# Gates of a mixture of experts spread through DRAM and applied to pairs of experts behind the second layer

**Profiler page.** How to read it: one execution, slowest core, us unless ns; L and a number is a source line. 1 busy time by engine, 2 the same in 40 slices (tenths; PEclk the granted TensorE clock), 3 DMA queues, 4 the chain that set the end, 5 groups by cost and what they waited for, 6 DMA issues and landing times.

```text
span 1182.8 us, 51556 instructions
## 1 busy us (share of the span) xinstructions
PE 1073.1 (91%) x19964; PEld 787.1 (67%) x19964; DVE 915.2 (77%) x2215; ACT 710.0 (60%) x1489; POOL 628.9 (53%) x634
## 2 busy tenths in 40 slices
PE   5789999999999999999999999999998667999995
PEld 2567777777777777777777777777776544445442
DVE  7877888888888888888888888888888573665653
ACT  4745666666666666666666666666665242676663
POOL 5784666666656666666655555566665021023232
PEclk8999999999999999999999999999999777999997
DMA  7676777776767777777777777777777530000000
GB/s 178 158 194 145 173 167 174 174 181 164 164 165 164 176 174 170 174 174 174 176 174 175 172 165 169 172 176 173 171 172 171 115 67 2 1 10 18 9 13 22
DMA packets 121358, 164.53 MB, mean 139 GB/s; under 512 B 44272, under 2 KB 55536, under 8 KB 121328
## 3 DMA queue, kind: packets, MB, share of 16 engines
q1 hardware_dynamic: 121328, 164.15, 59.5%
HBM read 109.28 MB, written 21.23 MB: 110 GB/s over the span
## 4 chain that ended last, share of the span: by engine, by line
PE 72%; DVE 11%; issue 5%; DMA 4%; ACT 3%; POOL 2%; SPq 2%; DVEq 0%; ACTq 0%; POOLq 0%
PE ZB L622 24%; PE SPS L605 12%; PE SPS L606 10%; PE ZB L590 8%; DVE PTZ L912 4%; PE ZB L595 4%; DMA XTB<-xt_scratch 3%; PE ZB L630 3%; PE ZB L798 3%; DVE SSB L972 2%; PE SPS L790 2%; SPq L415 2%; PE ZB L782 1%; PE ZB L816 1%; PE SPS L755 1%
## 5 line engine op out<-in xcount | busy, mean ns | idle before, releaser
L972 DVE CUSTOM_DVE_ANT_0 SSB<-SPS,MASK 128x640 f32<-128x640 f32 (+7 forms) x512 | 371.8, 745 | 126.8 <-PE SPS L606 115.5
L605 PE MATMUL SPS<-KHP,QS 128*128 (+2 forms) x768 | 327.8, 432 | 33.6 <-DVE NM L972 28.2
L1285 ACT ACTIVATE PRL<-SSB,NM 128x640 f32<-128x640 f32 (+3 forms) x256 | 253.3, 989 | 146.4 <-DVE NM L972 145.8
L622 PE MATMUL ZB<-PTZ,VR 32*64 32x256 f32 (+2 forms) x16384 | 322.0, 295 | 20.8 <-DVE PTZ L912 18.9
L622 PEld LDWEIGHTS ZB<-PTZ,VR 32*64 32x64 f32 x16384 | 271.2, 131 | 68.4 <-issue 53.2
L606 PE MATMUL SPS<-KLP,QS 128*128 (+2 forms) x768 | 261.6, 348 | 0.0
L459 POOL TENSOR_TENSOR X<-X,OT 128x512 f32 (+1 forms) x64 | 81.8, 1278 | 335.1 <-ACT OT L1295 326.6
L912 DVE STREAM_TRANSPOSE PTZ<-PRL 128x640 f32<-128x640 f32 (+3 forms) x256 | 258.6, 1030 | 0.0
L1285 ACT ACTIVATE PRS<-SSB,NM 128x128 f32<-128x128 f32 (+3 forms) x256 | 142.5, 558 | 153.2 <-DVE NM L972 153.2
L605 PEld LDWEIGHTS SPS<-KHP,QS 128*128 128x128 f32 x768 | 145.9, 190 | 111.8 <-issue 48.7
L442 POOL TENSOR_TENSOR QS<-RAW,QS 64x512 fp32r<-64x512 f32 x128 | 165.2, 1291 | 10.3
(11 more groups left out here) (171 smaller groups left out, 1078.7 us busy)
## 6 DMA issues: line engine op xcount, KB each, us to landing
VR<-v_scratch SPq DMA_DIRECT2D x256, 256.0 KB, 5.6
KHP<-KHP SPq DMA_DIRECT2D x64, 256.0 KB, 3.5
KLP<-KLP SPq DMA_DIRECT2D x64, 256.0 KB, 4.3
v_scratch<-V SPq DMA_DIRECT2D x32, 512.0 KB, 7.6
RSB<-rcp_scratch SPq DMA_DIRECT2D x64, 256.0 KB
XTB<-xt_scratch SPq DMA_DIRECT2D x62, 256.0 KB, 3.2
WQK<-in_W_q SPq DMA_DIRECT2D x33, 64.0 KB
WQK<-in_W_k SPq DMA_DIRECT2D x33, 64.0 KB
```

The costliest lines, as they stand in the source:

```text
L605: pe.matmul(SP_[n % 2][:, c0:c0 + wc], q, kh[:, c0:c0 + wc], start=True, stop=False)
L622: last = pe.matmul(ZB[h * DH:(h + 1) * DH, i, kt * TR:QT * TR], VR[rows, j, kt, h * DH:(h + 1) * DH], turned_block(h, kt, j, rows), start= ...
L972: v.tensor_tensor_reduce(out=SSB[n % 2][:, 0:w], in0=SP_[n % 2][:, 0:w], in1=MASK[:, S - w:S], scale=1.0, scalar=BIG, op0=ALU.add, op1=ALU ...
L1285: act.activation(exps_of(n), SSB[n % 2][:, 0:w], ACT.Exp, bias=NM[:, col:col + 1], scale=-1.0, accum_out=L[:, col:col + 1]).then_inc(exp_d ...
```

**Starting point.**

- median of 3 runs: 1182.24 us (1182.16 to 1185.28)
- profiled execution, own time: 1184.51 us
- profiled execution, span: 1182.8 us
- chain of waits, share of the span: PE 72%, DVE 11%, issue 5%, DMA 4%

**Computes.**

```
x = x + attention(layernorm(x))        # 4 sequences of 1024 tokens, width 128, 16 heads
x = x + experts(layernorm(x))

def experts(y):                        # n tokens, E = 8 experts, K = 2, M = 64, hidden H // 2 = 128
    cont   = (sigmoid(y @ enc_W + enc_b)) @ s2c_W + s2c_b
    logits = tanh(cont @ rW1 + rb1) @ rW2 + rb2
    probs  = softmax(logits); topw, topi = top_k(probs, 2); w = topw / topw.sum(-1)
    gates  = (one_hot(topi, E) * w[..., None]).sum(1)
    h = relu(einsum('nm,emh->enh', cont, We1) + be1)
    expert_out  = einsum('enh,ehm->enm', h, We2) + be2
    output_flat = einsum('enm,ne->nm', expert_out, gates)
    decoded = sigmoid(sigmoid(output_flat @ c2s_W + c2s_b) @ dec_W + dec_b)
    return layernorm(decoded) * ln_g + ln_b
```

**Modification.** The gates are transposed in blocks of 32 by VectorE, written to DRAM (one DMA) and read back onto all partitions (two DMAs, 512 KB each), with even experts on the lower 64 partitions and odd ones on the upper. The hidden layers go unmultiplied into the second layer; each pair of experts has a result in PSUM of its own, and VectorE adds the bias and multiplies by the gate in one instruction. GpSimd sums the four pairs. TensorE's transposes of the gates, the eight spreading products, the two bias products, ScalarE's copies of gates and output and VectorE's low half go away. The orders of all engines inside a chunk are new: ScalarE copies the next tokens (`turn_of`) ahead of the square root, VectorE takes the output's statistics ahead of the gate chain (`gates_2`).

```diff
 SP
+            def spread_gates(c, par):
+                sp.wait_ge(f_gt, c + 1)
+                sp.dma_start(gate_dram[par].rearrange("e (t i c) -> i (e t) c", t=TC, c=TR), GT).then_inc(f_written, DMA)
+                sp.wait_ge(f_written, c * DMA + DMA)
+                for h in range(2):
+                    sp.dma_start(GATES[par][h * M:(h + 1) * M],
+                                 gate_dram[par].rearrange("(p h) n -> h p n", h=2)[h].partition_broadcast(M)).then_inc(f_spread, DMA)
+            def chunk(c, par, first, last):
+                if not last:
+                    if not first:
+                        sp.wait_ge(f_og, c * 4)
+                    spread_gates(c + 1, 1 - par)
+                if not first:
+                    store(c - 1)
 GpSimd
+            def sum_pairs(c):
+                for i in (1, 2):
+                    gp.wait_ge(f_og, c * 4 + i + 1)
+                    gp.tensor_tensor(OG[0], OG[0], OG[i], ALU.add).then_inc(f_pairs, 1)
+                gp.wait_ge(f_og, c * 4 + 4)
+                gp.tensor_tensor(O, OG[0], OG[3], ALU.add).then_inc(f_o, 1)
 TensorE
         def pe_experts(pe, c, p):
-            pe.wait_ge(f_gh, c * E + 2 * p + 2)
-            for e in (2 * p, 2 * p + 1):
-                last = pe.matmul(Z[(e % 2) * M:(e % 2 + 1) * M, :], W2[:, e, :], GH[e % 4], start=(p == 0), stop=(e == E - 1))
+            pe.wait_ge(f_relu, c * E + 2 * p + 2)
+            wait(pe, f_og, c * 4 + (0, -2, -1, 1)[p])
+            for h in range(2):
+                last = pe.matmul(WB[p][h * M:(h + 1) * M, :], W2[:, 2 * p + h, :], H[(2 * p + h) % 4], start=True, stop=True)
 TensorE, order of a chunk, after
+  hidden 0, 1; encode c+1; hidden 2; experts 0; hidden 3; c2s c-1, 0; hidden 4; cont c+1; c2s c-1, 1;
+  experts 1; hidden 5; router c+1; hidden 6; decode c-1; logits c+1; experts 2; hidden 7; norm_turn c+2; experts 3
 VectorE
-            v.tensor_tensor(GH[e % 4], H[e % 2], GB[e % 2], ALU.mult).then_inc(f_gh, 1)
+        def dve_gate(v, c, par, p):
+            v.wait_ge(f_w2, c * 4 + p + 1)
+            if p == 0:
+                v.wait_ge(f_spread, c * (2 * DMA) + 2 * DMA)
+                wait(v, f_o, c)
+            v.scalar_tensor_tensor(OG[p], WB[p], BE2[:, p:p + 1], GATES[par][:, p, :], ALU.add, ALU.mult).then_inc(f_og, 1)
 VectorE, order of a chunk, after
+  low c+1; gate 0, 1; decoded c-1; gates_1 c+1; gate 2; out_stats c-1; gates_2 c+1; gate 3; out_norm c-1
 ScalarE
-                if first:
-                    f_deviations(act, 1)
-                else:
-                    out_deviation(c - 1)
                 if not last:
                     turn_of(c + 2)
-                experts(c)
+                if not first:
+                    out_deviation(c - 1)
```

More of the change, by code:

```diff
@@ L48 @@
 EPS = 1e-5
-GSTEPS = 14
+GSTEPS = 15
 DMA = 16
@@ L67, in build_program @@
         v_dram = nc.dram_tensor("v_scratch", (2, P, S), F32, kind="Internal").ap()
+        gate_dram = nc.dram_tensor("gate_scratch", (2, E, CH), F32, kind="Internal").ap()
         rcp_dram = nc.dram_tensor("rcp_scratch", (2, 2, P // TR * TC, TR), F32, kind="Internal").ap()
@@ L153, in build_program @@
         RW2, RB2, BE1 = BV[:, 8:16], BV[:, 16:24], BV[:, 24:32]
-        C2SB, BE2 = BV[:, 32:34], BV[:, 64:128]
+        C2SB, BE2 = BV[:, 32:34], BV[:, 64:64 + E // 2]
         WE1 = WF[:, 0:S].rearrange("p (e h) -> p e h", e=E)
         RW1 = WF[:, S:S + P]
-        BE2H, BE2L = WF[:, S + P:S + P + M], WF[:, S + P + M:S + 2 * P]
-        SPREAD = KL[0][:, 0, :].rearrange("p (e m) -> p e m", e=E)
-        GSTACK = KL[0][:, 1, P:P + CH]
         HIGH = KL[0][:, 0, :]
@@ L173, in build_program @@
         C32, T1 = (V[:, i * TC:(i + 1) * TC, :].rearrange("p t d -> p (t d)") for i in range(2))
-        GP = tiled(PRS[:, 0:CH])
+        O = PRS[:, 0:CH]
         small = lambda i, n=TC * E: PRS[:, CH + i:CH + i + n]
-        twice = lambda x: x[:, :, 0:2 * LOW].rearrange("p t (r e) -> p t r e", r=2)[:, :, :, 0:E]
         per = lambda x: x.rearrange("p (t e) -> p t e", e=E)
@@ L182, in build_program @@
         F = [PTZ[:, i * CH:(i + 1) * CH] for i in range(12)]
-        H, GH, O, SMT = F[0:2], F[2:6], F[6], F[7:9]
+        H, OG, SMT = F[0:4], F[4:8], F[8:10]
+        GE, GT = (PRS[:, 2 * CH + 512 + i * TC * E:2 * CH + 512 + (i + 1) * TC * E] for i in range(2))
+        GATES = [VR[:, i * 2:i * 2 + 2, :, :].rearrange("p a t c -> p (a t c)").rearrange("p (e n) -> p e n", n=CH) for i in range(2)]
         DT, DD = tiled(F[10]), tiled(F[11])
@@ L199, in build_program @@
         GB = [SP_[0][:, 0:CH], SP_[0][:, CH:S]]
+        WB = [Z, GB[0], GB[1], Z]
         A0, A1 = SP_[1][:, 0:CH], SP_[1][:, CH:S]
@@ L236, in build_program @@
         f_r1 = sem("f_r1"); f_t1 = sem("f_t1"); f_lg = sem("f_lg"); gate_step = sem("gate_step"); f_ex = sem("f_ex")
-        f_gates = sem("f_gates"); f_gt = sem("f_gt"); f_ghigh = sem("f_ghigh"); f_glow = sem("f_glow"); f_spread = sem("f_spread")
-        f_h = sem("f_h"); f_g = sem("f_g"); f_relu = sem("f_relu"); f_gh = sem("f_gh"); f_w2 = sem("f_w2"); f_o = sem("f_o")
+        f_gates = sem("f_gates"); f_gt = sem("f_gt"); f_written = sem("f_written"); f_spread = sem("f_spread")
+        f_h = sem("f_h"); f_relu = sem("f_relu"); f_w2 = sem("f_w2"); f_og = sem("f_og"); f_pairs = sem("f_pairs"); f_o = sem("f_o")
         f_c2s = sem("f_c2s"); f_smt = sem("f_smt"); f_dec = sem("f_dec")
@@ L412, in load_ffn @@
                          (ENCB, a["enc_b"].rearrange("(m p) -> p m", p=P)), (C2SB, a["c2s_b"].rearrange("(m p) -> p m", p=P)),
-                         (BE1, a["be1"].rearrange("e h -> h e")), (BE2[0:E], a["be2"]),
-                         (BE2[LOW:LOW + E], a["be2"])]:
+                         (BE1, a["be1"].rearrange("e h -> h e")),
+                         (BE2[0:M], a["be2"].rearrange("(p h) m -> h m p", h=2)[0]),
+                         (BE2[M:P], a["be2"].rearrange("(p h) m -> h m p", h=2)[1])]:
                     sp.dma_start(dst, src, allow_slow_non_contiguous=True).then_inc(f_loaded, DMA)
@@ L423, in store @@
                 sp.wait_ge(f_out, c + 1)
+                sp.nop(nofuse=True)
                 sp.dma_start(out_tiles[:, bass.ds(c * TC, TC), :], OUT).then_inc(stored, DMA)
-            with sp.Fori(0, NC) as c:
-                store(c)
-            sp.wait_ge(stored, NC * DMA)
+            def spread_gates(c, par):
+                sp.wait_ge(f_gt, c + 1)
+                sp.nop(nofuse=True)
+                sp.dma_start(gate_dram[par].rearrange("e (t i c) -> i (e t) c", t=TC, c=TR), GT).then_inc(f_written, DMA)
+                sp.wait_ge(f_written, c * DMA + DMA)
+                sp.nop(nofuse=True)
+                for h in range(2):
+                    sp.dma_start(GATES[par][h * M:(h + 1) * M],
+                                 gate_dram[par].rearrange("(p h) n -> h p n", h=2)[h].partition_broadcast(M)).then_inc(f_spread, DMA)
+            sp.wait_ge(pv_done, STEPS * QT)
+            spread_gates(0, 0)
+            def chunk(c, par, first, last):
+                if not last:
+                    if not first:
+                        sp.wait_ge(f_og, c * 4)
+                        sp.nop(nofuse=True)
+                    spread_gates(c + 1, 1 - par)
+                if not first:
+                    store(c - 1)
+            each_chunk(sp, chunk)
+            store(NC - 1)
+            sp.wait_ge(stored, NC * DMA + DMA)
         def split_q(gp, it, s):
@@ L542, in finish @@
                 gp.wait_ge(nrm_free, c + 2)
+                gp.wait_ge(stored, (c + 1) * DMA)
+                gp.nop(nofuse=True)
                 gp.tensor_tensor(OUT, PRO, LNBB.unsqueeze(1).broadcast_to([P, TC, D]), ALU.add).then_inc(f_shifted, 1)
@@ L545, in finish @@
                 gp.tensor_tensor(OUT, OUT, X[:, bass.ds(c * TC, TC), :], ALU.add).then_inc(f_out, 1)
[L546 to L549, removed]
             gp.wait_ge(f_rs, 1)
@@ L556, in _ @@
             gp.memset(PRO[:, 0, 0:1], 0.0).then_inc(nrm_free, 1)
+            gp.memset(OUT[:, 0, 0:1], 0.0).then_inc(stored, DMA)
+            def sum_pairs(c):
+                for i in (1, 2):
+                    gp.wait_ge(f_og, c * 4 + i + 1)
+                    wait(gp, f_pairs, c * 2 + i - 1)
+                    gp.nop(nofuse=True)
+                    gp.tensor_tensor(OG[0], OG[0], OG[i], ALU.add).then_inc(f_pairs, 1)
+                gp.wait_ge(f_og, c * 4 + 4)
+                gp.wait_ge(f_pairs, c * 2 + 2)
+                gp.nop(nofuse=True)
+                gp.tensor_tensor(O, OG[0], OG[3], ALU.add).then_inc(f_o, 1)
             def chunk(c, par, first, last):
@@ L562, in chunk @@
                     gp.wait_ge(f_rs, 2)
-                else:
+                sum_pairs(c)
+                if not first:
                     finish(c - 1)
@@ L768, in pe_logits @@
             last.then_inc(f_lg, 1)
[L770 to L776, removed]
         def pe_hidden(pe, c, par, e):
@@ L783, in pe_hidden @@
```

(108 more changed lines are left out.)

**Effect.** Run time went down by 1.7%.

| | before | after |
|---|---|---|
| median, four runs each on one chip | 1183.76 us (1182.16 to 1185.75) | 1162.3 us (1161.05 to 1167.39) |
| ratio to the kernel before | | 0.9834, 95% interval 0.9801 to 0.9866 |
| profiled execution, span | 1182.8 us | 1160.0 us |
| PE busy, span | 1073.1 us | 1039.1 us |
| POOL busy, span | 628.9 us | 658.7 us |

The change made the kernel 1.7% faster. The period after is read from the chain of waits (start us, us, engine, tile, line), at gate 3, which is the last of a chunk; these lines answer to those of the earlier trace rows.

The account below looks back on a forecast made before the run. The gates' loop through DRAM and VectorE, about 20 us, was to replace TensorE's 21.45 us as the bound. Seven periods give 10 us, the first chunk 4, the end loses about 1: 1182 - 13 = 1169 us, range 1152 to 1188.

Parts of the forecast that it names:

- TensorE bounds a chunk of the experts' part: Experts' part before the change: TensorE busy nearly all the time at full clock, a chunk taking 21.45 us.
- A part of what TensorE saves is not collected: Each chunk after the change: TensorE's work falls to about 17.4 us, but the period only to about 20 us.
- VectorE's part in the loop through DRAM: VectorE's work from the gates' arrival to the next gates, added to a round trip of some 9 to 10 us.
- gates 0 and 1: VectorE's first two multiplications by the gates once these are back from DRAM: 1.4 us per chunk.
- decoded sum, logits' steps, gate 2, and the waits between: VectorE's work after the first two gates, with the exponential: together near 3 us per chunk.
- statistics of the output: VectorE's statistics of the output, inside the chunk-to-chunk loop: 1.8 us per chunk.
- gate chain and transposition: VectorE's steps that make the next gates, five of them 0.42 us each: 4.5 us in all per chunk.
- this loop, not TensorE, sets the period: Chunk to chunk, the gates' trip through DRAM plus VectorE's work, about 20 us, was to set the period.
- the forecast's way to a much faster kernel: A quick spread of the gates through DRAM leaves the period at TensorE's 17.4 us, time near 1152 us.
- The first chunk: Start of the experts' part: no wait for gates before its second layers, a gain of 4 us.
- The end: End of the kernel: a loss of about 1 us, as GpSimd's sum is longer than ScalarE's copy.
- The forecast rival: TensorE idles 2.5 us per chunk, its clock falls, costing 4 to 5 us: 1187 us; chance of slower 0.21.

**Why the prediction was right, and where its sum was off.**

The forecast was 1169 us, the kernel took 1162.3 us, against 1183.76 us before.

**The main cause of the gain is TensorE's time.** The prediction said that TensorE bounds a chunk of the experts' part, and that the change takes about 4 us of its 21.45 us per chunk: eight spreading products (2.7 us), the transposes, two bias products and waits around them. With this work and the waits for it left out of the old kernel, and nothing else moved, the period fell to 18.94 us and the ratio to the kernel before to 0.9788 (0.9747 to 0.983); the change itself reached 18.75 us and 0.9834 (0.9801 to 0.9866). The change does without that work and keeps the result right, by the trip through DRAM and the multiplication behind the second layer. No gain of the multiplication's new place was found beyond it. A kernel that spreads the gates through DRAM and still multiplies ahead of the second layer was not run.

**A part of what TensorE saves is not collected.** The prediction expected this, and it held: TensorE waits 0.42 us for ScalarE and up to 0.87 us for the last gate in a chunk, so its own work is about 18.75 - 0.87 - 0.42 = 17.5 us, 4 us less than before, yet the period fell by 2.7 us only. Seven periods gave 19.7 us in the traces.

**The first step that failed is the size of VectorE's part in the loop through DRAM.** This loop runs from one chunk's gates to the next: VectorE transposes them, they are written to DRAM and read back onto all partitions, and VectorE multiplies pairs of experts by them (gates 0 to 2) and works out the next ones, behind which comes gate 3. The prediction summed a loop of 20 us: 9 to 10 us from the transposed gates through DRAM to gate 0, and 10.7 us for VectorE from gate 0 to the next transposed gates. The trace has 9.70 and 9.06 us. VectorE's terms were:

| term | predicted | measured |
|---|---|---|
| gates 0 and 1 | 1.4 us | 1.33 us |
| decoded sum, logits' steps, gate 2, and the waits between | 3 us | 2.53 us |
| statistics of the output | 1.8 us | 1.06 us |
| gate chain and transposition | 4.5 us | 4.14 us |

Durations of single instructions were added up, but VectorE's instructions overlap. In the kernel after, the output's statistics are four instructions of 278 ns and four of 153 ns, 1.7 us in sum, and take 1.06 us from the first start to the start of the next work. The 1.25 us by which the period came out shorter than 20 us is worth 9 us over seven chunks. With it the forecast gain of 13 us becomes 22 us; the medians differ by 21.5 us (1183.76 to 1162.3).

**That "this loop, not TensorE, sets the period" was half of the truth.** The prediction did not name a second loop of very nearly the same length. TensorE's first pair of second layers needs the PSUM bank that gate 3 empties, and gate 3 stands behind the gate chain (the steps that work out the next gates) on VectorE. With the gates no longer reloaded from DRAM in each chunk, the period fell only from 18.75 to 18.67 us, and the time was 1163.35 us. So the forecast's way to a much faster kernel, a quick spread with 1152 us, was closed by the second loop, and it is in part chance that a sum over the first loop alone came near the period. With gate 3 moved into the gate chain, and the reload kept, the period rose to 20.02 us (ratio 0.9946), as that edit makes the loop through DRAM longer. With both it fell to 18.3 us; the medians (1161.47 and 1162.3 us) do not tell this run from the kernel after, only the periods do.

**The ends.** The first chunk was forecast to give 4 us; it gave 4.0, but about 1 us of that was already there when the attention's last output was added (its start at 985.37 us instead of 986.40); why is not known. The end was forecast to lose 1 us by GpSimd's sum, and lost 0.9.

**The slower side, a fallen clock.** The forecast rival was that TensorE idles 2.5 us per chunk and pays with its clock. It did not come: the waits are 0.4 to 0.9 us, and the granted clock is 1.00 from 1010 to 1110 us. It is a real danger all the same. With gate 3 moved into the gate chain and the reload kept, TensorE idled 2.71 us in one chunk, and its next four products took 1.88 us instead of 1.08, at a granted clock of 0.75. With two orders of the change turned round (output's statistics behind the gate chain, square root ahead of the next tokens' copy) TensorE idled 4.2 us in a chunk, its granted clock went to 0.86 to 0.93, the period to 23.7 to 24.3 us, and the kernel took 1194.85 us, 1.0% more than before. The prediction gave these orders no term. Against 1162.3 us they are worth 32.6 us: with both turned round the same change loses. Of the two, only the copy ahead of the square root is new in the change; the kernel before already took the statistics ahead of the gate chain.

**What to carry to other kernels.**

When a round trip through DRAM replaces work of the bounding engine, add up the loop from iteration to iteration with measured rows, and look for a second loop over the buffers (here a PSUM bank freed by the last step of a chain): here the removal of one loop moved the period by 0.1 us, as the other was as long. Add up from start to start, as instructions of one engine overlap. In an engine with a fixed order, put first what another engine waits for, and behind it what waits for a late result; here two such places together were worth 32.6 us, more than the change's whole gain of 21.5 us.

**What the runs showed of the hardware.**

VectorE's operations with both inputs in SBUF stop while GpSimd adds two tiles in SBUF. In the run with the orders turned round, VectorE's step of 32 elements a partition, which takes 0.19 us elsewhere, took 1.20 us as GpSimd's sum ran from 1057.20 us:

```profile
1057.32 1.20 DVE L1126 TENSOR_TENSOR PRS<-PRS 128x32 f32<-128x32 f32 x1
```

```profile
1057.20 1.26 POOL L587 TENSOR_TENSOR PTZ<-PTZ 128x512 f32<-128x512 f32 x1 [3.29 <-DVE PTZ L1151]
```

The step ended at 1058.52, just behind the sum's end at 1058.46. The gates (L1151, one operand from PSUM) kept their 0.75 us throughout. The Trainium skill's page "SBUF — State Buffer", section "SBUF: two separate sides", says that the two engines share one pair of ports under an exclusive lock, which a VectorE operation with two SBUF inputs needs when GpSimd's operation reads SBUF, and that the loser blocks fully. The trace agrees, with 1.20 us instead of 0.19. It matters for this change, as it gives GpSimd three more such sums of 1.27 us per chunk.

Writing 128 rows of gates to DRAM and reading 1 MB back onto all partitions took 9.70 us from the end of the gates to the first use, of which 2.0 us lay between the two issues (1052.10 to 1054.14).
